# Values projected during the scatter; a wide softmax with 16 exps per batch, the maximum as their bias, sums by ScalarE's accumulator and turned copies by VectorE

## The edit

The value projection of all 16 batches moves out of the wide loop into the first mixture, to run beside the scatter: plain fp32 matmuls, copied out by ScalarE (low half) and VectorE (high half) to four SBUF buffers and stored to DRAM, 512 KB a batch; the wide loop loads them back. The split operands go. In the wide loop VectorE no longer subtracts the maximum or sums: it writes the maximum, negated and scaled, as a bias, and ScalarE does 16 exps of 128 columns per batch, straight from PSUM, with their sums in its accumulator. VectorE takes over the copies of the turned probabilities. GpSimd's routing tables start once the first attention's scores are done, instead of after the operand split; the loads of the fc1 and fc2 weights of the last expert are issued after the first store; the spread of the experts' biases goes between the weight copies.

```diff
 def pe_wide: iteration
-                            pe.wait_ge(W["shifted"], G * (b - 1) + 2 * half + 2)
+                            pe.wait_ge(W["probs"], G * (b - 1) + 2 * half + 2)
...
-                if there(i + 2):
-                    b = i + 2
-                    pe.wait_ge(W["ctx_low"], b + 1)
-                    for half in range(2):
-                        pe.wait_ge(W["through"], G * b + half + 3)
-                        cols_v = slice(512 * half, 512 * half + 512)
-                        nc.tensor.matmul(bank[:, 4 + half, :], ctxT_hi[p0][:, :], x1_v_hi[:, cols_v], start=True, stop=False)
-                        nc.tensor.matmul(bank[:, 4 + half, :], ctxT_hi[p0][:, :], x1_v_lo[:, cols_v], start=False, stop=False)
-                        nc.tensor.matmul(bank[:, 4 + half, :], ctxT_lo[p0][:, :], x1_v_hi[:, cols_v], start=False,
-                                         stop=True).then_inc(W["v_ps"], 1)
 def act_wide: iteration
-                        act.wait_ge(W["shifted"], G * (i + 1) + g + 1)
-                        pr = probs[p1][:, HG * g:HG * g + HG, :]
-                        nc.scalar.activation(pr, pr, ACT.Exp, scale=WH ** -0.5).then_inc(W["probs"], 1)
+                        act.wait_ge(W["lowered"], G * (i + 1) + g + 1)
+                        if later(i + 1, 2):
+                            act.wait_ge(W["turn_ps"], G * (i - 1) + g + 1)
+                        for j in range(HG):
+                            h = HG * g + j
+                            ins = nc.scalar.activation(probs[p1][:, h, :], quarters(g)[:, j, :], ACT.Exp, scale=WH ** -0.5,
+                                                       bias=low[p1][:, h:h + 1], accum_out=den1[p1][:, h:h + 1])
+                        ins.then_inc(W["probs"], 1)
...
                 exps(0)
-                turned_probs(0)
-                turned_probs(1)
                 exps(1)
-                turned_probs(2)
-                turned_probs(3)
 def dve_wide: iteration
-                        nc.vector.tensor_tensor(probs[p1][:, hs, :], quarters(g),
-                                                peak[p1][:, hs].unsqueeze(2).to_broadcast([P, HG, P]),
-                                                ALU.subtract).then_inc(W["shifted"], 1)
+                        nc.vector.tensor_scalar(low[p1][:, hs], peak[p1][:, hs], -WH ** -0.5, None,
+                                                ALU.mult).then_inc(W["lowered"], 1)
+
+                def turned_probs(g):
+                    if there(i):
+                        dve.wait_ge(W["turn_ps"], G * i + g + 1)
+                        if g == 0 and later(i, 1):
+                            dve.wait_ge(W["av_ps"], 2 * i)
+                        nc.vector.tensor_copy(probsT[:, HG * g:HG * g + HG, :], quarters(4 + g % 2)).then_inc(W["probsT"], 1)
...
-                        nc.vector.tensor_reduce(den1[p1][:, hs], probs[p1][:, hs, :], AX.X, ALU.add).then_inc(W["sum_chain"], 1)
...
                 soften(0)
                 soften(1)
+                turned_probs(0)
+                turned_probs(1)
                 soften(2)
...
+                turned_probs(2)
                 soften(3)
+                turned_probs(3)
 def sp_wide: load
+                sp.dma_start(v_wide[p][:, :], v_ahead[b, :, :]).then_inc(W["v"], 16)
 def pe_mixture
+            def turn_context(b):
+                if b >= 2:
+                    pe.wait_ge(VA["turned"], b - 1 + V_PAST)
+                nc.tensor.transpose(bank[:, 6 + b % 2, 0:P], ctx_all[:, b, :], ident[:, :]).then_inc(VA["turned_ps"], 1)
+
+            def value_columns(b):
+                if b + 1 < NB:
+                    turn_context(b + 1)
+                pe.wait_ge(VA["turned"], b + 1 + V_PAST)
+                for half, taken in enumerate((VA["low"], VA["high"])):
+                    if b:
+                        pe.wait_ge(taken, b + V_PAST)
+                    nc.tensor.matmul(bank[:, 4 + half, :], v_ctxT[b % 2][:, :], x1_v[:, 512 * half:512 * half + 512],
+                                     start=True, stop=True).then_inc(VA["ps"], 1)
+
             if s.layer == 0:
-                for e in range(2, E):
+                for e in range(2, 4):
                     turn(e)
+                pe.wait_ge(s["slot"], 1 + s.past["slot"])
+                turn_context(0)
+                for e in range(4, E):
+                    turn(e)
+                    if e < E - 1:
+                        value_columns(e - 4)
+                for b in range(E - 5, NB):
+                    value_columns(b)
 def sp_mixture
+        def keep_values(sp, b):
+            sp.wait_ge(VA["low"], b + 1 + V_PAST)
+            sp.wait_ge(VA["high"], b + 1 + V_PAST)
+            sp.dma_start(v_ahead[b, :, :], v_keep[b % KEEP][:, :]).then_inc(VA_KEPT[b % KEEP], 16)
...
+                    if e == E - 1:
+                        keep_values(sp, 0)
...
+            if s.layer == 0:
+                for b in range(1, NB):
+                    keep_values(sp, b)
             sp.wait_ge(s["placed"], 16 * TOP * NB + s.past["placed"])
 def act_mixture
+            def values_low(b):
+                if b + 1 < NB:
+                    context_taken(b + 1)
+                act.wait_ge(VA["ps"], 2 * b + 1 + V_PAST)
+                if b >= KEEP:
+                    act.wait_ge(VA_KEPT[b % KEEP], 16 * (b // KEEP) + V_PAST)
+                nc.scalar.activation(v_keep[b % KEEP][:, 0:512], bank[:, 4, :], ACT.Copy).then_inc(VA["low"], 1)
 def dve_mixture
+            if s.layer == 0:
+                for b in range(NB):
+                    dve.wait_ge(VA["ps"], 2 * b + 2 + V_PAST)
+                    if b >= KEEP:
+                        dve.wait_ge(VA_KEPT[b % KEEP], 16 * (b // KEEP) + V_PAST)
+                    V.tensor_copy(v_keep[b % KEEP][:, 512:1024], bank[:, 5, :]).then_inc(VA["high"], 1)
```

More of the change, by code:

```diff
@@ L162, in decoder @@
         x1_v = sb("x1_v", [P, WB * P])
-        x1_v_hi = sb("x1_v_hi", [P, WB * P], F32R)
-        x1_v_lo = sb("x1_v_lo", [P, WB * P], F32R)
         x1_o = sb("x1_o", [P, WB, P])
@@ L190, in decoder @@
         slots_out = [nc.dram_tensor(f"slots_out{l}", [TOP * NB * P + TILES * P, P], F32, kind="Internal").ap() for l in range(2)]
+        k_ahead = nc.dram_tensor("k_ahead", [NB, P, WB * P], F32, kind="Internal").ap()
+        v_ahead = nc.dram_tensor("v_ahead", [NB, P, WB * P], F32, kind="Internal").ap()
         f_stats = sb("f_stats", [P, CH, 6])
@@ L305, in pool_routing @@
             pool = nc.gpsimd
-            made = [1] * (CONSTS + 2)
+            made = [1] * CONSTS
             def make(instruction):
@@ L340, in decoder @@
         FIRST_CONSTS = 4
-        ALL_CONSTS = 50
+        ALL_CONSTS = 48
         CONSTS = 18
@@ L460, in decoder @@
         peak = [hb(f"peak{p}", [P, H]) for p in range(2)]
+        low = [hb(f"low{p}", [P, H]) for p in range(2)]
         values = [hb(f"values{p}", [P, H, BAND]) for p in range(4)]
@@ L469, in decoder @@
         mergedT = [hb(f"mergedT{p}", [P, P]) for p in range(2)]
-        ctxT_hi = [hb(f"ctxT_hi{p}", [P, P], F32R) for p in range(2)]
-        ctxT_lo = [hb(f"ctxT_lo{p}", [P, P], F32R) for p in range(2)]
         v_wide = [hb(f"v_wide{p}", [P, WB * P]) for p in range(2)]
@@ L640, in pool_phase @@
             pool.wait_ge(L["vec"], 16 * (len(vec_loads) - N_FIRST))
-            nc.gpsimd.tensor_copy(x1_v_hi[:, :], x1_v[:, :]).then_inc(L["const"], 1)
-            pool.wait_ge(L["const"], CONSTS + 1)
-            nc.gpsimd.tensor_tensor(x1_v_lo[:, :], x1_v[:, :], x1_v_hi[:, :], ALU.subtract).then_inc(L["const"], 1)
+            pool.wait_ge(A["shift"], NCA)
             pool_routing()
@@ L1266, in dve_linear @@
             skewed(dve, iteration, *LINEAR)
-        W = sems("wide", """ctx ctx_low stat rstd normed both_ps both through_ps through score_ps shifted probs sums clean
-                            turn_ps probsT av_ps wideT v_ps v out_ps done chain sum_chain stat_chain pool_chain""")
+        W = sems("wide", """ctx v stat rstd normed both_ps both through_ps through score_ps lowered probs sums clean
+                            turn_ps probsT av_ps wideT out_ps done chain stat_chain pool_chain""")
         WIDE = (-3, 3, 13, 15)
@@ L1280, in sp_wide @@
             after_previous(sp, N_WIDE)
+            for k in range(KEEP):
+                sp.wait_ge(VA_KEPT[k], 16 * (NB // KEEP) + V_PAST)
             def load(b, p):
@@ L1288, in load @@
                 sp.dma_start(ctx_rows[p][:, :], a["ctx_1024"][b, :, :]).then_inc(W["ctx"], 16)
+                if later(b, 2):
+                    sp.wait_ge(W["av_ps"], 2 * (b - 1))
+                    take(sp, L["passed"])
+                if later(b, 1):
+                    sp.wait_ge(W["v"], 16 * b)
+                sp.dma_start(v_wide[p][:, :], v_ahead[b, :, :]).then_inc(W["v"], 16)
             load(0, 0)
@@ L1297, in pe_wide @@
             after_previous(pe, N_WIDE)
-            pe.wait_ge(L["const"], CONSTS + 2)
```

(62 more changed lines are left out.)

## What the kernel has to compute

```python
def _L1_xattn_ref(x, context, Wq, Wk, Wv, Wo):
    H, DH = 16, 64
    q = (x @ Wq).reshape(B, L, H, DH).transpose(0, 2, 1, 3)
    k = (context @ Wk).reshape(B, R, H, DH).transpose(0, 2, 1, 3)
    v = (context @ Wv).reshape(B, R, H, DH).transpose(0, 2, 1, 3)
    scores = jnp.einsum('bhld,bhrd->bhlr', q, k) * DH ** -0.5
    attn = jax.nn.softmax(scores, axis=-1)
    out = jnp.einsum('bhlr,bhrd->bhld', attn, v)
    return out.transpose(0, 2, 1, 3).reshape(B, L, H * DH) @ Wo
...
x = x + _L0_attn_ref(_layernorm(x), ...)
x = x + _L0_xattn_ref(_layernorm(x), ctx_1024, ctx_1024, ...)
x = x + _L0_ffn_ref(_layernorm(x), ...)           # attention, then 8 experts, top 2
x = x + _L1_attn_ref(_layernorm(x), ...)          # linear attention
x = x + _L1_xattn_ref(_layernorm(x), ctx_1024, ...)   # the wide attention
x = x + _L1_ffn_ref(_layernorm(x), ...)           # 8 experts, top 2
```

## The kernel as it stood

| stretch (us) | what runs | PE busy | DVE busy | ACT busy | POOL busy | granted clock |
|---|---|---|---|---|---|---|
| whole span | | 76% | 57% | 52% | 42% | 0.869 mean |
| 380 to 400 of the span | scatter, last weight turns | 5.66 | 1.36 | 6.21 | 15.12 | 0.59 |
| 400 to 420 | scatter's end, first tiles | 5.53 | 0.77 | 3.50 | 12.95 | 0.52 |
| 660 to 680 | wide stage | 19.07 | 12.57 | 12.79 | 7.97 | 1.00 |
| 700 to 720 | wide stage | 19.07 | 13.41 | 13.38 | 8.03 | 1.00 |

### One profiled run, no edit

One profiled execution on the slowest core, in us unless ns is written; L12 is line 12 of the kernel. 1 busy time (PEld: TensorE's weight loads), 2 busy tenths in 40 slices (PEclk: granted clock), 3 DMA queues, 4 the chain that ended last, 5 costly groups with the idle time before them and its releaser, 6 DMA issues.

```text
span 993.6 us, 20991 instructions
## 1 busy us (share of the span) xinstructions
PE 759.1 (76%) x7085; PEld 630.0 (63%) x7085; DVE 567.1 (57%) x1586; ACT 519.0 (52%) x1357; POOL 415.7 (42%) x605
## 2 busy tenths in 40 slices
PE   4756999999999684399838779999999972069950
PEld 3544677777777472299815568888888861069940
DVE  3865566777765350066447757766776665026545
ACT  2433677776665243277614446666666643046632
POOL 3264445555543217645512123333333333754533
PEclk9977899999999555599959989999999985579975
DMA  6104000000000033231120000000000042141122
GB/s 186 49 0 210 1 2 2 3 2 2 1 3 1 1 119 107 71 97 39 36 84 1 0 15 7 4 7 5 5 3 3 1 125 67 54 120 43 36 91 60
DMA packets 42402, 41.36 MB, mean 42 GB/s; under 512 B 4503, under 2 KB 36845, under 8 KB 42061
## 3 DMA queue, kind: packets, MB, share of 16 engines
q1 hardware_dynamic: 36908, 25.44, 8.8%
q0 software_dynamic: 4544, 9.38, 2.9%
q10 hardware_dynamic: 864, 5.45, 1.3%
HBM read 24.65 MB, written 15.61 MB: 41 GB/s over the span
## 4 chain that ended last, share of the span: by engine, by line
PE 64%; DVE 12%; issue 9%; POOL 6%; ACT 4%; DMA 4%; SPq 0%; DVEq 0%; POOLq 0%; ACTq 0%
PE bank L1705 7%; PE bank L1715 7%; PE bank L1355 6%; PE bank L811 5%; PE bank L799 5%; PE bank L848 3%; PE bank L1338 3%; POOL slots_in L1845 3%; PE bank L1372 3%; PE bank L1325 2%; PE bank L1312 2%; PE bank L795 2%; PE bank L886 1%; DVE probs L1501 1%; PE bank L1636 1%
## 5 line engine op out<-in xcount | busy, mean ns | idle before, releaser
L1475 POOL TENSOR_TENSOR probs<-probs,den 128x512 f32<-128x512 f32 x64 | 65.7, 1040 | 147.2 <-DVE den L1512 147.2
L983 POOL TENSOR_SCALAR_AFFINE_SELECT probs<-probs 128x512 f32<-128x512 f32 x128 | 79.6, 635 | 104.3 <-ACT probs L898 103.4
L1858 POOL DMA_INDIRECT slots_out<-tile_y,tile_rows x78 | 77.8, 998 | 81.8 <-DVE tile_y L2056 78.9
L1025 DVE TENSOR_REDUCE peakw<-bank 128x4 f32<-128x512 f32 x128 | 82.4, 686 | 50.7 <-PE bank L799 50.4
L898 ACT ACTIVATE probs<-bank 128x512 f32<-128x512 f32 x128 | 73.0, 598 | 72.6 <-PE bank L811 72.6
L1815 ACT ACTIVATE hidden<-bank,w 128x128 f32<-128x128 f32 x312 | 89.0, 369 | 39.7 <-DVE w L2050 35.9
L2043 DVE COPY w<-experts 128x512 f32 x78 | 33.5, 430 | 116.2 <-PE bank L1705 78.0
L1705 PE MATMUL bank<-tileT,w 128*128 128x128 f32 x624 | 86.2, 283 | 0.5 <-ACT tileT L1807 0.5
L1845 POOL DMA_INDIRECT slots_in<-m_rows,slot x64 | 61.7, 964 | 53.1 <-DVE slot L2005 34.2
L1715 PE MATMUL bank<-w,hidden 128*128 128x128 f32 x624 | 82.8, 277 | 0.0
L1705 PEld LDWEIGHTS bank<-tileT,w 128*128 128x128 f32 x624 | 79.1, 199 | 2.6 <-issue 1.3
(11 more groups left out here) (344 smaller groups left out, 1880.1 us busy)
## 6 DMA issues: line engine op xcount, KB each, us to landing
slots_in<-spare ACTq DMA_DIRECT2D x2, 2535.0 KB, 11.3
tile_rows<-slots_in SPq DMA_DIRECT2D x8, 520.0 KB
w_rows<-in_L_ffn_fc_w SPq DMA_DIRECT2D x16, 256.0 KB, 3.2
pairs<-slots_out SPq DMA_DIRECT2D x16, 256.0 KB, 3.4
experts<-in_L_ffn_W SPq DMA_DIRECT2D x16, 256.0 KB, 5.4
slots_out<-tile_y,tile_rows POOLq DMA_INDIRECT x78
slots_in<-m_rows,slot POOLq DMA_INDIRECT x64, 2.3
ctx_rows<-in_ctx SPq DMA_DIRECT2D x16, 64.0 KB, 1.8
```

The lines of the kernel that those rows point to most:

```text
L983: nc.gpsimd.affine_select(out=pr, in_=pr, compare_op=ALU.is_ge, fill=0.0, base=0, pattern=[[0, HG], [1, P]], channel_multiplier=-1).then_i ...
L1025: nc.vector.tensor_reduce(spread[:, :, g, 0:2], quarters(g % 2).rearrange("p (v j) k -> p v j k", v=2), AX.X, ALU.max).then_inc(NS["peaks" ...
L1475: nc.gpsimd.tensor_tensor(probs[p1][:, hs, :], probs[p1][:, hs, :], den[p1][:, hs].unsqueeze(2).to_broadcast([P, HG, P]), ALU.mult).then_i ...
L1858: nc.gpsimd.indirect_dma_start(slots_out[s.layer], bass.IndirectOffsetOnAxis(tile_rows[:, t, P:P + 1].bitcast(U32), 0), tile_y[t % SEND][: ...
```

## Expected

TensorE was taken to bound the wide attention, at 14.19 us a batch. From 996.3 us, the loop's 9 us came off and 4 us for a later first tile went on: about 991 us, range 975 to 1012.

## On the chip

New time over old: 1.0143, so slower.

The kernel after takes 1010.71 us (1008.51 to 1015.23, 4 runs) against 996.93 us, a ratio of 1.0143 with a 95% interval of 1.0098 to 1.0189: slower, by about 14 us. The profiled execution took 1015.23 us and its span is 1013.5 us, 19.9 us over the one before.

A forecast was written before the change was run, and what follows sets the result against it.

The forecast's parts named there:

- The removed value matmuls: Wide attention loop: six value matmuls, 1.40 us of a 14.19 us batch on TensorE, leave; part should be lost again.
- the loop comes to about 13.6 us: Wide attention: time from one batch's score matmuls to the next falls from 14.19 us to about 13.6, 0.6 us a batch.
- a gain of 9 us: Wide loop: 0.6 us a batch saved, about 9 us in 16 batches.
- VectorE's passes: Wide softmax: VectorE gives up two 128x512 passes per group (0.69 us for the subtraction), gains a copy of about that size.
- the last exps end close to the point where TensorE wants to write the next scores: Wide loop: scores stay in PSUM until read; ScalarE's last exps, after all four projection copies, end near TensorE's next score write.
- The size of the exps: Wide softmax on ScalarE: sixteen small exps, 0.37 us per 128x128 activation with a bias, so 1.5 us a group.
- The sum: Whole kernel: 996.3 us less 9 for the wide loop plus 4 for the later first tile, about 991 us.
- The scatter: First mixture: value projection nearly fits into the scatter's 40 us at full clock; first tile some 4 us later, partly repaid.
- The forecast's rival: Under the scatter: clock stays at half, values end 25 us late against the loop's 9, so 1012 us; slower overall 0.28.
- The 8.4 MB of stores: Value stores under the scatter: 37 us at the rate of the 2.5 MB copies (11.3 us each).

## Review

### Why the prediction was wrong

The main cause of the slowdown is the place of the turned copies. The value products of a batch wait for four copies of its turned probabilities. The change moved them from ScalarE to VectorE, between the maxima and biases of the next batch, and at the same time made ScalarE's exps long, so on either engine they now stand behind more of the next batch's softmax. With the whole change kept and the copies alone put back on ScalarE, ahead of the next batch's exps, the kernel took 987.73 us instead of 1010.71, and the wide loop (first to last score matmul) 199.9 us instead of 215.7: a loss of 14 us against the 996.93 us of before became a gain of 9. On ScalarE the order alone does it: with the same copies between the exps the kernel took 1003.38 us and the loop 214.4 us. On VectorE the pair is that of two kernels with one exp of 512 columns per group (without bias and sums): with the copies on VectorE 1006.29 us and a loop of 213.4 us, with the copies on ScalarE 974.86 and 188.7 us.

- **The removed value matmuls: right in kind, over-counted.** The prediction had 1.40 us a batch leave the loop and part of it lost again. With the values moved and the old softmax kept, the kernel took 985.14 us against 997.15 us beside it, ratio 0.988 (0.9859 to 0.9901), and the loop fell from 210.4 to 198.8 us: 0.77 us a batch. Most of the rest went into waits: for the copies TensorE waited 1.06 us a batch instead of 0.93, and 0.4 us for the context's load, a wait that was not there before.
- **The step that failed: "the loop comes to about 13.6 us".** From one batch's score matmuls to the next it took 14.8 us in the two batches that the chain of waits was read for, and 14.4 us in the mean; the loop grew by 5.3 us where a gain of 9 us was forecast. The prediction counted VectorE's passes, found the copy about as long as the subtraction that it replaced, and put the wait for the copies at no more than before. But before, the copies ran on ScalarE beside VectorE's maxima. From the first maximum to the end of the last copy it took 4.64 us before and 6.30 us after; these 1.66 us, with 0.4 us of waiting for the context, are more than the 1.40 us removed. Work of equal length on an engine with spare time was put into the one series that TensorE waits for.
- **The wrong bottleneck was named inside that step.** The prediction had the last exps end close to the point where TensorE wants to write the next scores. TensorE's waits between 660 and 760 us list no exp, only copies (13.1 us, against 6.5 us before) and the context (2.7 us); the chain of waits does pass through the last exps in one of two batches, by way of VectorE's reciprocals, which stand in front of the next maxima. The size of the exps was right: in the timeline a group of four with its reads starts 1.39 us before the next (686.92 to 688.31 us), against 1.5 forecast. Yet the exps are not innocent: putting the copies back between them alone left the loop at 214.4 us, and one exp of 512 columns per group, without bias and sums, with the copies still on VectorE left it at 213.4 us; the two together gave 188.7 us and 974.86 us.
- **A term left out: the tail.** The sum was a gain per batch times 16 and had nothing for the end of the loop. From the last score to the last addition to x it took 24.9 us against 15.1, two thirds of the 15 us lost. VectorE does the next mixture's normalisation ahead there, and the last batch's copies waited behind it, for 3.78 us of TensorE's time. Then TensorE's granted clock was 0.50 (820 to 824 us; it had been busy for 0.22 of the 4 us before): eight transposes took 1.94 us instead of 1.11 and the last value products 3.64 us instead of 1.92, 2.5 us in all. With the copies on ScalarE between the exps the tail was 17.7 us, and the same products took 1.92 us.
- **The scatter: nearly right, and its rival fell.** Four microseconds were forecast for projecting the values there; from the routing's mask matmul to the first score of the wide stage it took 219.0 us against 218.9 us (217.8 to 220.8 us in the other kernels with the move), so the move cost at most 2 us in the end (the first tile of routed tokens came up to 3 us later, and part or all of that came back before the wide stage). The forecast's rival had TensorE's clock stay at half under the scatter, for 1012 us: that the measured 1010.71 us lies so close to it, and inside the stated range of 975 to 1012 us, is luck, since the loss came from elsewhere. The granted clock was 0.92 from 370 to 414 us, with TensorE busy for 40.09 of 44 us there. The 8.4 MB of stores, 3.1 us for each of 16, kept up: between 370 and 414 us no copy into their buffers waited for one.
- **The rule behind the queue.** In the tail a copy whose transpose was done 2.9 us earlier began only when VectorE's normalisation before it had ended. The Trainium skill, PSUM — Partial Sum Buffer, section Engine vs sequencer instructions, says: "ScalarE/VectorE/GpSimdE queues are strict FIFO." The timelines of both engines agree: 1003.38 - 987.73 = 15.65 us between the two orders of ScalarE's queue are what it costs here.

Still open: how much of the exps' remaining cost lies in the reads of the accumulator (58.0 us of records in 64 groups, overlapping the exps) and how much in their being sixteen instructions instead of four. The order of the copies ahead of the maxima on VectorE itself was not tried: that the copies are what costs there is shown, that it is their place behind the maxima rests on the trace. A copy took 0.69 us on VectorE and 0.61 us on ScalarE; that difference alone would be 0.08 x 4 x 15, an estimated 5 of the 24.7 us between the two loops with one exp per group (213.4 and 188.7 us).

### What to carry to other kernels

When an operation moves to another engine, ask which operation there it will stand behind, and whether the one that waits for it is the bottleneck; equal lengths say nothing of that wait. In a skewed loop, whose iteration works on several batches at once, put the copies that finish batch i ahead of the work that starts batch i+1 in a queue that runs in order (shown here for ScalarE). Count the loop's tail as a term of its own, above all where another stage's work was put ahead into it.

### What the runs showed of the hardware

- TensorE's clock rose under the first mixture's scatter, where the values are now projected: it was granted 0.54 from 345 to 370 us, where TensorE was busy for 20.53 of 25 us, and 0.92 from 370 to 414 us, where it was busy for 40.09 of 44 us. Four 128x512 fp32 matmuls took 3.87 us in it (granted clock 1.00 from 408.7 to 412.7 us); in the kernel before two took 3.78 us at a granted clock of 0.50 (387 to 391.2 us).
- An exp with an accumulator output is two records, 387 and 226 ns in the mean, but they overlap: the exps of a group start 0.35 us apart, and four 128x128 exps with sums take 1.39 us, where one of 128x512 without sums took 0.63 us out of SBUF and 0.60 us out of PSUM.
- Between 20 and 50 us of the span the same instructions had a granted clock of 0.66 in one execution and 1.00 in another, and the mask's matmul of the first mixture's routing came 4.8 us apart (at 368.7 and 363.9 us); what set it was not looked for.
